# Softmax in a fused transformer block: the maximum subtracted by sixteen biased exponentials per tile on ACT in place of one POOL subtraction

## What was changed

DVE's maximum is written negated. POOL's subtraction and its semaphore steps go. ACT waits for the maximum directly and takes the exponential head by head, sixteen activations of 128x64 in place of one of 128x1024, each with that head's negated maximum as its per-partition bias. The order of ACT's steps within the round stays.

```diff
-        att_pool = Done(sem("att_pool"), ["sub0", "sub1", "xres", "sub2", "sub3"])
+        att_pool = Done(sem("att_pool"), ["xres"])
...
-                v.reduce_max(mx[:, i, :], fs[i][:], axis=AX).then_inc(*att_dve.step(f"max{i}"))
+                v.reduce_max(mx[:, i, :], fs[i][:], axis=AX, negate=True).then_inc(*att_dve.step(f"max{i}"))
...
             def exp(i, s):
-                act.wait_ge(att_pool.sem, att_pool.at(f"sub{i}", s))
-                fn(fs[i][:], fs[i][:], ACT.Exp).then_inc(*att_act.step(f"exp{i}"))
+                act.wait_ge(att_dve.sem, att_dve.at(f"max{i}", s))
+                for n in range(H):
+                    last = fn(fs[i][:, n, :], fs[i][:, n, :], ACT.Exp, bias=mx[:, i, n:n + 1])
+                last.then_inc(*att_act.step(f"exp{i}"))
...
-            def sub(i, s):
-                pool.wait_ge(att_dve.sem, att_dve.at(f"max{i}", s))
-                gp.tensor_tensor(fs[i][:], fs[i][:], mx[:, i, :].unsqueeze(2).to_broadcast([P, H, S]),
-                                 ALU.subtract).then_inc(*att_pool.step(f"sub{i}"))
-
...
                 if rear: x2_sum(r)
-                if att: sub(0, j)
                 if post: rstd(pmv, prs, post_dve, post_pool, "", p)
-                if att: sub(1, j); residual(j)
+                if att: residual(j)
                 if front: rstd(fmv[:, 0], frs[:, 0], front_dve, front_pool, 0, f)
-                if att: sub(2, j)
                 if post: low(range(HF), p)
                 if front: rstd(fmv[:, 1], frs[:, 1], front_dve, front_pool, 1, f)
-                if att: sub(3, j)
                 if front: shifts(f)
```

## The computation

```python
x = _ln(src) * (1.0 + scale) + shift
q = (x @ Wq + bq).reshape(B, S, N_HEAD, HEAD_DIM).transpose(0, 2, 1, 3)
k = (x @ Wk + bk).reshape(B, S, N_HEAD, HEAD_DIM).transpose(0, 2, 1, 3)
v = (x @ Wv + bv).reshape(B, S, N_HEAD, HEAD_DIM).transpose(0, 2, 1, 3)
scores = jnp.einsum('bhqd,bhkd->bhqk', q / math.sqrt(HEAD_DIM), k)
scores = scores + attention_bias
scores = jnp.where(src_mask, -jnp.inf, scores.astype(jnp.float32))
probs = jax.nn.softmax(scores, axis=-1).astype(v.dtype)
ctx = jnp.einsum('bhqk,bhkd->bhqd', probs, v)
ctx = ctx.transpose(0, 2, 1, 3).reshape(B, S, D)
x = x + (ctx @ Wo + bo)
h = _ln(x) * g2 + beta2
ff = _gelu2(h @ W1 + b1) @ W2 + b2
return x + ff
```

## The kernel as it stood

| | before |
|---|---|
| time, median of 3 | 1491.3 us |
| the profiled execution's own time | 1488.19 us |
| its span | 1486.4 us |
| PE busy | 1261.5 us, 85% |
| DVE busy | 1057.1 us, 71% |
| ACT busy | 594.8 us, 40%, 1027 instructions |
| POOL busy | 603.3 us, 41%, 590 instructions |
| mean granted TensorE clock | 0.954 of full speed |
| the chain that ended last | PE 36%, DVE 27%, issue 12%, POOL 5%, ACT 4% |

### Profiler output for the unedited kernel

The page is one execution under the profiler, slowest core; times in us unless marked ns, Lnnn a source line. Parts: engine busy times, 40 slices in busy tenths (PEclk is TensorE's granted clock), DMA queues, the critical chain, the costliest instruction groups (busy, mean ns, idle before and its releaser), DMA issues.

```text
span 1486.4 us, 22383 instructions
## 1 busy us (share of the span) xinstructions
PE 1261.5 (85%) x6776; PEld 889.4 (60%) x6776; DVE 1057.1 (71%) x2449; ACT 594.8 (40%) x1027; POOL 603.3 (41%) x590
## 2 busy tenths in 40 slices
PE   1478737789989999999999999999999999998876
PEld 1244324566666666666666666666666666666754
DVE  4788734586969696968686868686868687877443
ACT  2111103344444444444444444445454535353332
POOL 4111124334444444444454544444444445443322
PEclk9999988799999999999999999999999999999897
DMA  4122120111110101010101010111111010100000
GB/s 140 60 88 76 59 96 32 50 32 47 37 57 29 63 28 64 28 64 28 64 28 64 28 64 28 56 36 48 44 42 50 33 59 32 60 28 15 15 1 29
DMA packets 27486, 70.54 MB, mean 47 GB/s; under 512 B 4674, under 2 KB 11332, under 8 KB 27460
## 3 DMA queue, kind: packets, MB, share of 16 engines
q1 hardware_dynamic: 25412, 68.11, 13.4%
q0 software_dynamic: 2048, 2.10, 0.5%
HBM read 59.72 MB, written 10.49 MB: 47 GB/s over the span
## 4 chain that ended last, share of the span: by engine, by line
PE 36%; DVE 27%; issue 12%; POOL 5%; ACT 4%; DVEq 1%; DMA 0%; POOLq 0%; ACTq 0%
PE ps_l L841 14%; PE ps_l L798 5%; PE ps_l L808 4%; DVE tok L1007 4%; DVE fs L946 4%; DVE ctok L1000 3%; POOL bigl L1315 2%; PE ps_o L750 2%; PE ps_s L724 2%; PE ps_l L882 2%; DVE ht L1060 2%; POOL xt L1297 2%; DVE rc L957 2%; DVE tok L1015 2%; DVE pst L987 1%
## 5 line engine op out<-in xcount | busy, mean ns | idle before, releaser
L1302 POOL TENSOR_TENSOR fs<-fs,mx 128x1024 f32<-128x1024 f32 x64 | 129.0, 2016 | 211.5 <-DVE mx L948 211.5
L1315 POOL TENSOR_TENSOR bigl<-ht,bigh 128x512 fp32r<-128x512 f32 x128 | 177.6, 1401 | 89.5 <-ACT bigh L1206 89.3
L1060 DVE SCALAR_TENSOR_TENSOR ht<-tz 128x512 f32<-128x512 f32 x128 | 110.6, 881 | 77.0 <-ACT tz L1202 52.4
L1201 ACT ACTIVATE tz<-ps_l,tanh_b 128x512 f32<-128x512 f32 x128 | 87.6, 684 | 172.5 <-PE ps_l L841 168.4
L750 PEld LDWEIGHTS ps_o<-vbd,ptr 128*128 128x128 f32 x1024 | 124.8, 196 | 51.2 <-issue 26.8
L750 PE MATMUL ps_o<-vbd,ptr 128*128 128x68 f32 x1024 | 132.5, 282 | 17.3 <-DVE ctok L962 12.8
L957 DVE RECIPROCAL rc<-ps_o 64x8 f32<-64x8 f32 x256 | 52.3, 204 | 100.3 <-PE ps_o L750 96.1
L1161 ACT ACTIVATE fs<-fs 128x1024 f32<-128x1024 f32 x64 | 67.4, 1054 | 84.8 <-POOL fs L1302 84.5
L1166 ACT ACTIVATE ptr<-ps_l 128x512 f32<-128x512 f32 x128 | 69.4, 593 | 75.0 <-PE ps_l L735 75.0
L1206 ACT ACTIVATE bigh<-ht 128x512 fp32r<-128x512 f32 x128 | 80.5, 632 | 35.9 <-DVE ht L1060 35.8
L841 PE MATMUL ps_l<-hh,w1h 128*128 128x512 f32 x256 | 90.3, 436 | 1.2 <-DVE hl L1051 1.2
(11 more groups left out here) (223 smaller groups left out, 2772.8 us busy)
## 6 DMA issues: line engine op xcount, KB each, us to landing
fs<-in_fside SPq DMA_DIRECT2D x64, 512.0 KB, 3.2
xin<-in_x SPq DMA_DIRECT2D x32, 512.0 KB, 3.3
out<-xin SPq DMA_DIRECT2D x16, 512.0 KB, 3.0
w<-in_w SPq DMA_DIRECT2D x2, 1024.0 KB
gel<-gout SPq DMA_DIRECT2D x16, 128.0 KB, 1.7
gcur<-gel SPq DMA_DIRECT2D x16, 128.0 KB, 2.4
wsel<-in_expert_w,gnow POOLq DMA_INDIRECT x64, 2.4
wada<-in_wada SPq DMA_DIRECT2D x1, 512.0 KB
```

Of the source, the lines that this page charges most:

```text
L1060: v.scalar_tensor_tensor(ht[:, f % 2, :], tz[:, f % 2, 0, :], 1.0, tz[:, f % 2, 1, :], ALU.add, ALU.mult).then_inc(*post_dve.step(f"ff{f}"))
L1201: fn(tz[:, f % 2, 0, :], rb(f"w1_{f}"), ACT.Tanh, bias=tanh_b1[:, f:f + 1], scale=0.851)
L1302: gp.tensor_tensor(fs[i][:], fs[i][:], mx[:, i, :].unsqueeze(2).to_broadcast([P, H, S]), ALU.subtract).then_inc(*att_pool.step(f"sub{i}"))
L1315: gp.tensor_tensor(bigl[:, f % HF, :], ht[:, f % 2, :], bigh[:, f % HF, :].bitcast(F32), ALU.subtract).then_inc(*post_pool.step(f"lo{f}"))
```

## Forecast, written ahead of the run

The prediction took the chain of waits through DVE, ACT and TensorE as the bound. Tiles 0 and 1 (1.3 us) plus tile 3 (3.1) gave 4.4 us per round, times 16 = 70 us, so 1560 us, range 1525 to 1595.

## Timing with the edit

The kernel now needs 3.0% more time.

The changed kernel takes 1535.47 us (median of 4 runs, 1534.8 to 1537.33), the one before 1490.6 us beside it: a ratio of 1.0302 with an interval of [1.028, 1.0324]. That is 45 us slower. The profiled execution's span is 1534.0 us, against 1486.4.

The account below looks back on a forecast made before the run.

Parts of the forecast that it names:

- Cost of a short activation: ACT's exponentials: 64 elements cost 0.26 us each, sixteen 4.2 us per tile, 3.1 us more than now.
- The 57% given for ACT: ACT's busy share over the whole kernel: it rises from 40% to about 57%.
- Tile 3: Exponential of tile 3: starts behind other ACT work, TensorE waits for its end, so all 3.1 us reach the path.
- Tiles 0 and 1: Exponentials of tiles 0 and 1: the second holds the hh copies back by about 1.3 us a round.
- Tile 2: Exponential of tile 2: the added time is hidden because DVE works without a pause there.
- What POOL gains meets no wait that ends last: POOL without its subtractions: the shifts come about 1.3 us earlier, but this shortens nothing on the path.
- the factor: Step from one round to the whole kernel: 4.4 us per round counted for all 16 rounds, 70 us.

## Review

### Why the prediction was right about the side and too high in the time

The prediction said 1560 us, range 1525 to 1595, slower. Measured are 1535.5 us, within the range; the loss is 45 us where the sum said 70. The kernel works in rounds of four tiles; the parts of a round below run from DVE's addition of the bias in one tile to that in a later one.

**The main cause.** Each of the sixteen activations of 128x64 costs about 0.24 us, a tile's exponentials 3.92 us in place of 1.05, and at tile 3 TensorE waits for their end. With the same kernel but one biased 128x1024 exponential per tile in their place, the time is 1460.7 us: the number of activations alone costs 75 us, what it does to the clock included. With tile 3 alone changed the kernel takes 1538.9 us, 48 more than before, and so the whole loss; with tile 3 alone as before 1504.3 us. Giving up POOL's subtraction gives 30 us back (1490.4 to 1460.7), and 45 is left.

**Cost of a short activation: right, a little high.** The sum took 0.26 us each, from a 4-element tanh with a bias (251 ns) and a slope from longer ones, which gave 0.30 us for one alone; measured are 334 ns alone and 239 ns from one start to the next, 3.92 us per tile and not 4.2. The 57% given for ACT does not follow from that: 3.1 us more on 64 tiles are 51% of 1560 us, and 51% was measured. The Trainium skill, page "ScalarE: Activation LUTs", section "What ACT_TABLE_LOAD costs", gives about 280 ns + 0.833 ns per element with a pointer bias, and back-to-back overlap of about 93 ns: for 64 elements an estimate of 333 ns, 240 ns apart. The trace agrees within two nanoseconds. The overlap was there to be read before as well: two 128x512 activations of 593 ns took 1.09 us together.

**Tile 3: right in kind, with a term missing.** The step was that the exponential there waits for other ACT work, so that all of its added length reaches the path. The added length is 2.87 us a round; TensorE's wait for it went from 0.97 to 4.81 us. Missing was the clock: in that wait it fell to half, and the transposes and q behind it took 1.97 and 4.79 us in place of 1.09 and 3.70, 1.37 us a round up to tile 3's context product. With TensorE kept busy by idle transposes through the wait, they took 1.09 and 3.70 again, and the stretch was 1.39 us shorter. The Trainium skill, "TensorE: Matmul & The Clock Gate", section "HAM oscillation — how this bites in real kernels", tells of the same pattern, a wait in each turn of a loop after which the products start at half clock; the granted clock here, 1.00 to 0.50 within the wait, agrees. Not every fall here is of that pattern: one came after 12 us of work with no wait in the profile (below).

**Tiles 0 and 1: over-estimated.** The step was that two exponentials hold back ACT's two copies of the normalised, transposed tokens out of PSUM (`hh`) by 1.3 us. They did hold them, by 0.55 us (12.93 us after the round's start in place of 12.38), and this part of the round grew by 0.52. Before, ACT had stood idle 1.22 us ahead of those copies, waiting for TensorE, so much of the added length filled idle time.

**Tile 2: right that the added time is hidden.** DVE works through it. But this part of the round became 0.77 us shorter, which the prediction did not have.

**"What POOL gains meets no wait that ends last": this step failed.** It counted POOL's relief only as earlier shifts. POOL's subtraction had also been slowing DVE, which was on the chain: the feed-forward product that overlapped it took 1.60 us and takes 0.69 now; DVE's four normalisations of a round, 0.4 us each, had taken 2.83 us, one beside it and one beside a POOL copy that it had pushed there, and take 1.38 now; DVE's busy time fell by 40 us with the same instructions. POOL's additions of the norm's shift, which end 1.2 us earlier, also no longer run beside the product pair ahead of tile 3's exponential (1.87 to 1.29 us), so that the exponential starts 0.58 us sooner. With idle subtractions put back on POOL, which no other engine waits for, the changed kernel takes 1561.2 us, 26 more, of which an estimated 8 come with a clock that falls later or once more in seven of 13 rounds; and DVE is busy for 1057.6 us again, as before the change (1057.1). The Trainium skill, "SBUF — State Buffer", section "Who interferes with whom", has DVE and GpSimd share a port pair that one holds for a whole instruction while the other is blocked; a normalisation of up to 1991 ns beside a subtraction of 2.0 us, and of 414 ns at most in the changed kernel, fits that.

**Where 70 us became 45.** The sum had 4.4 us a round, 16 times. In the rounds compared the loss is 3.3 us (78.51 less 75.19). Of the 4.4, 0.8 were too much for tiles 0 and 1 and 0.2 for tile 3's length. The two terms missing nearly cancel, which is luck: 1.37 for the clock, and 1.35 the other way for POOL's relief (0.77 in tile 2, 0.58 ahead of tile 3's exponential). The rest is the factor: 13 of the 16 rounds are steady, their mean loss is 3.44 us, and 13 times that is 45 us. That the changed kernel with the idle subtractions, 1561 us, lies at the predicted 1560 is luck of the same kind: its mean round is 5.1 us longer than before, 13 times, and some 6 us lie outside those rounds.

What stays open: why the clock falls where it does. It fell once a round before as well (864.3 to 867.7 us), where it cost nothing (with one biased exponential per tile, rounds with and without such a fall have the same 37.5 us in tile 3's stretch), and with tile 3 as before and the others changed it fell over q and, in every other round, over the feed-forward.

### What to carry to other kernels

Splitting one activation into sixteen to get a per-head bias multiplies the cost that each instruction has whatever its length: here 0.24 us for 64 elements, where 1024 in one take 1.15 us. Ask which of the exponentials has an engine waiting for its end; there the whole difference counts, and a longer wait of TensorE may cost its clock on top. Work taken off POOL is worth more than its own wait: look for DVE instructions that are slower than their own median beside it, and price those.

### What the runs showed of the hardware that was not expected

- A POOL operation that nothing waits for costs 48 us (1460.7 to 1508.6, with one biased exponential per tile) or 26 us (1535.5 to 1561.2, with sixteen), four 128x1024 subtractions a round: by running beside DVE, by standing ahead of POOL's own later steps, and because the clock then falls at costlier places (an estimated 11 and 8 us in the two profiles, the fall in the part of tiles 0 and 1 not counted); the first two shares were not separated. Not only the normalisation with one tensor input is slowed (0.41 to 1.02 or 1.25 us, once 1.99) but also a product of two SBUF tensors (0.69 to 1.60 or 1.75 us).
- TensorE's granted clock fell to half after waits of 2.5 and 4.8 us, but also after 12 us of matmuls with no wait in the profile (at 1133.3 us in the kernel with the idle transposes), where four 512-wide products took 1.91 us in place of 1.09. With the fall in the wait removed, another lay on the path in seven of 13 rounds: 7 us were saved where 22 were expected.
- What a fall costs goes by its place. In one and the same execution, tile 3's stretch is 37.5 us with no fall or one about the tile's start, and 39.0 with one over the second half of the feed-forward.
- The bias operand makes a 128x1024 exponential 1.15 us long in place of 1.05.
